# Writing hid in place in PSUM, and mixing the L2 weights on GpSimd

## The diff under test

`hid` is no longer an SBUF tile. VectorE writes it over the up product in the PSUM bank it reads, and `hid_hi` and `hid_lo` are made from that bank. The bank is held until `hid_lo` is made, so there are three up banks; the gate product has one bank left, and its next product waits for gelu of the step before. The L2 mixing leaves VectorE: GpSimd makes all 2 x 8 products in two operations of 1,024 columns, folds them in three and applies the mask in one, after it has split weight set 2 and before it splits set 3. The products use the buffers of `silu` and `hid3`, which the tail needs later. The tail's banks are assigned anew.

```diff
--- before.py
+++ after.py
@@ -41,7 +41,7 @@
     TOP = 2
     LORA_SCALE = 32.0 / R
     ROUTE_SCALE = 1.0 / 12
-    assert D == P and E * R == P and E == 8
+    assert D == P and E * R == P and E == 8 and E * P == HC * S and B == 2
 
 
     BLOCKS = [(0, 0), (0, 1)] + [(1 + TOP * b + k, b) for b in range(B) for k in range(TOP)]
@@ -51,13 +51,14 @@
     LAG = 2
     GATE, UP, DOWN = range(3)
     RING = 3
+    UPS = 3
 
     WARM_BEFORE_X, WARM_AFTER_X = 4, 2
     ROUTE_STEPS = 5
     FOLDS = [P >> k for k in range(1, P.bit_length())]
+    GROUP_FOLDS = [E >> k for k in range(1, E.bit_length())]
     EXPERT = 2
-    MIX = 3
-    PREP = MIX + E + 1
+    PREP = 12
     PAIR = 2
     OUT_PARTS = B * J // PAIR
     X1_STEP = PREP + 10
@@ -94,7 +95,6 @@
         w_hi = sb("w_hi", [P, SETS, 3, I], F32R)
         w_lo = sb("w_lo", [P, SETS, 3, I], F32R)
         gelu = sb("gelu", [P, 2, S])
-        hid = sb("hid", [P, RING, S])
         hid_hi = sb("hid_hi", [P, RING, S], F32R)
         hid_lo = sb("hid_lo", [P, RING, S], F32R)
 
@@ -129,16 +129,18 @@
         ug_bias = sb("ug_bias", [P, B, 2 * HC])
         x1_hi = sb("x1_hi", [P, B, S], F32R)
         x1_lo = sb("x1_lo", [P, B, S], F32R)
-        silu = sb("silu", [P, HC, S])
-        hid3 = sb("hid3", [P, HC, S])
+        scratch = sb("scratch", [P, 2, HC * S])
+        silu = scratch[:, 0, :].rearrange("p (c s) -> p c s", c=HC)
+        hid3 = scratch[:, 1, :].rearrange("p (c s) -> p c s", c=HC)
+        mix_prod = scratch[:, :, :].rearrange("p b (g t) -> p b g t", g=E)
         hid3_hi = sb("hid3_hi", [P, B, HC, S], F32R)
         hid3_lo = sb("hid3_lo", [P, B, HC, S], F32R)
         result = gelu
         zeros = sb("zeros", [P, P], F32R)
         table_scratch = sb("table_scratch", [P, 4])
 
-        gate_ps = [ps("gate_ps0"), ps("gate_ps1")]
-        up_ps = [ps("up_ps0"), ps("up_ps1")]
+        gate_ps = ps("gate_ps")
+        up_ps = [ps(f"up_ps{k}") for k in range(UPS)]
         acc_ps = [ps("acc_ps0"), ps("acc_ps1")]
         work_ps = [ps("work_ps0"), ps("work_ps1")]
 
@@ -196,12 +198,12 @@
 
         def tail_banks(u, c):
 
-            return {(0, 0): work_ps, (0, 1): (up_ps[0], gate_ps[0]),
-                    (1, 0): (acc_ps[1], gate_ps[1]), (1, 1): work_ps}[u, c]
+            return {(0, 0): work_ps, (0, 1): (up_ps[1], up_ps[2]),
+                    (1, 0): (acc_ps[1], up_ps[0]), (1, 1): work_ps}[u, c]
 
         def out_bank(u, k):
 
-            return ((acc_ps[0], up_ps[1]), (up_ps[0], gate_ps[0]))[u][k][:, :].rearrange("p (j m d) -> p j m d", j=PAIR, m=2)
+            return ((acc_ps[0], gate_ps), (up_ps[1], up_ps[2]))[u][k][:, :].rearrange("p (j m d) -> p j m d", j=PAIR, m=2)
 
         block = ctx.enter_context(nc.Block())
 
@@ -282,6 +284,22 @@
                 nc.gpsimd.tensor_tensor(w_lo[:, s, m, :], w_raw[:, s, m, :], f32(w_hi[:, s, m, :]),
                                         ALU.subtract).then_inc(w_lo_ready[s][m], 1)
 
+            def mix():
+
+                pool.wait_ge(l2_in, 16 * 2)
+                for b in range(B):
+                    nc.gpsimd.tensor_tensor(mix_prod[:, b, :, :], mix_w[:, :, :],
+                                            cond_all[:, b, :].unsqueeze(2).to_broadcast([P, E, P]),
+                                            ALU.mult).then_inc(mix_step, 1)
+                for fold, half in enumerate(GROUP_FOLDS):
+                    pool.wait_ge(mix_step, B + fold)
+                    nc.gpsimd.tensor_tensor(mix_prod[:, :, 0:half, :], mix_prod[:, :, 0:half, :],
+                                            mix_prod[:, :, half:2 * half, :], ALU.add).then_inc(mix_step, 1)
+                pool.wait_ge(mix_step, B + len(GROUP_FOLDS))
+                nc.gpsimd.tensor_tensor(mix_acc[:, :, :], mix_prod[:, :, 0, :],
+                                        mask_sb[:, :].unsqueeze(1).to_broadcast([P, B, P]),
+                                        ALU.mult).then_inc(masked_ready, 1)
+
             split_weight(0, DOWN)
             for m in range(3):
                 split_weight(1, m)
@@ -295,6 +313,7 @@
             nc.gpsimd.tensor_copy(b1_wide[:, :], b1_col[:, 0:1].to_broadcast([P, P])).then_inc(b1_wide_ready, 1)
             for m in range(3):
                 split_weight(2, m)
+            mix()
             for s in range(3, SETS):
                 for m in range(3):
                     split_weight(s, m)
@@ -404,14 +423,14 @@
                 act.wait_ge(gate_ready, n + 1)
                 if n >= 2:
                     act.wait_ge(hid_ready, n - 1)
-                nc.scalar.activation(gelu[:, n % 2, :], gate_ps[n % 2][:, :], ACT.Gelu_apprx_tanh).then_inc(gelu_ready, 1)
+                nc.scalar.activation(gelu[:, n % 2, :], gate_ps[:, :], ACT.Gelu_apprx_tanh).then_inc(gelu_ready, 1)
 
             def hid_high(n):
 
                 act.wait_ge(hid_ready, n + 1)
                 if n >= RING:
                     act.wait_ge(down_done, n - RING + 1)
-                nc.scalar.activation(hid_hi[:, n % RING, :], hid[:, n % RING, :], ACT.Copy).then_inc(hid_hi_ready, 1)
+                nc.scalar.activation(hid_hi[:, n % RING, :], up_ps[n % UPS][:, :], ACT.Copy).then_inc(hid_hi_ready, 1)
 
             for n in range(STEPS):
                 gelu_gate(n)
@@ -492,29 +511,9 @@
             shared_lo(UP, P, I)
             shared_hi(DOWN, 0, I)
 
-            def mix(g):
-
-                for b in range(B):
-                    y = cond_all[:, b, g:g + 1]
-                    if g == 0:
-                        dve.wait_ge(l2_in, 16 * 2)
-                        op = nc.vector.tensor_scalar(mix_acc[:, b, :], mix_w[:, g, :], y, None, ALU.mult)
-                    else:
-                        dve.wait_ge(mix_step, B * (g - 1) + b + 1)
-                        op = nc.vector.scalar_tensor_tensor(mix_acc[:, b, :], mix_w[:, g, :], y, mix_acc[:, b, :],
-                                                            ALU.mult, ALU.add)
-                    op.then_inc(mix_step, 1)
-
             def prepare(n):
                 if 1 <= n <= ROUTE_STEPS:
                     route_weights(n - 1)
-                if MIX <= n < MIX + E:
-                    mix(n - MIX)
-                if n == MIX + E:
-                    dve.wait_ge(mix_step, B * E)
-                    nc.vector.tensor_tensor(mix_acc[:, :, :], mix_acc[:, :, :],
-                                            mask_sb[:, :].unsqueeze(1).to_broadcast([P, B, P]),
-                                            ALU.mult).then_inc(masked_ready, 1)
 
             def leave_work_banks(n):
 
@@ -561,13 +560,13 @@
                 dve.wait_ge(hid_hi_ready, n)
                 if n >= RING:
                     dve.wait_ge(down_done, n - RING + 1)
-                nc.vector.tensor_copy(hid_hi[:, n % RING, :], hid[:, n % RING, :]).then_inc(hid_hi_ready, 1)
+                nc.vector.tensor_copy(hid_hi[:, n % RING, :], up_ps[n % UPS][:, :]).then_inc(hid_hi_ready, 1)
 
             def hid_low(n):
                 dve.wait_ge(hid_hi_ready, n + 1)
                 if n >= RING:
                     dve.wait_ge(down_done, n - RING + 1)
-                nc.vector.tensor_tensor(hid_lo[:, n % RING, :], hid[:, n % RING, :], f32(hid_hi[:, n % RING, :]),
+                nc.vector.tensor_tensor(hid_lo[:, n % RING, :], up_ps[n % UPS][:, :], f32(hid_hi[:, n % RING, :]),
                                         ALU.subtract).then_inc(hid_lo_ready, 1)
 
             def split_x1(u):
@@ -617,16 +616,17 @@
             def hidden(n):
 
                 s, b, c = step_parts(n)
+                up = up_ps[n % UPS][:, :]
                 dve.wait_ge(gelu_ready, n + 1)
                 dve.wait_ge(up_ready, n + 1)
                 if s == 0:
-                    op = nc.vector.tensor_tensor(hid[:, n % RING, :], up_ps[n % 2][:, :], gelu[:, n % 2, :], ALU.mult)
+                    op = nc.vector.tensor_tensor(up, up, gelu[:, n % 2, :], ALU.mult)
                 else:
                     k = (s - 1) % TOP
                     if n == B * C:
                         dve.wait_ge(route_step, B + ROUTE_STEPS)
-                    op = nc.vector.scalar_tensor_tensor(hid[:, n % RING, :], up_ps[n % 2][:, :], w_route[:, b, k:k + 1],
-                                                        gelu[:, n % 2, :], ALU.mult, ALU.mult)
+                    op = nc.vector.scalar_tensor_tensor(up, up, w_route[:, b, k:k + 1], gelu[:, n % 2, :],
+                                                        ALU.mult, ALU.mult)
                 op.then_inc(hid_ready, 1)
 
             for n in range(STEPS):
@@ -687,12 +687,14 @@
                 s, b, c = step_parts(n)
                 xT = (xT_hi[:, b, :], xT_lo[:, b, :])
                 cols = slice(c * P, (c + 1) * P)
-                for m, banks, read, done in ((GATE, gate_ps, gelu_ready, gate_ready), (UP, up_ps, hid_ready, up_ready)):
-                    dst, w = banks[n % 2][:, :], (w_hi[:, s, m, cols], w_lo[:, s, m, cols])
```

(17 more changed lines are left out.)

## The program it belongs to

```python
# L0: two of eight experts and a shared one
w, sel = top_k(softmax(cond), 2); w = w / w.sum()
x = x + sum_e w_e * ((gelu(x @ gate_e) * (x @ up_e)) @ down_e) + shared(x)      # 128 -> 512 -> 128
# L1
x = x + x @ W_base.T + b_base + 2 * lora(x, cond, As, Bs)
# L2: eight 128x128 weights, mixed for each batch
w_bot = einsum('bg,got->bot', cond, weight * mask)
x = x + einsum('bnt,bot->bno', x, w_bot) + bias
# L3: the expert is argmax(cond)
x = x + (silu(x @ Wu.T + bu) * (x @ Wg.T + bg)) @ Wd.T + bd
```

## The kernel as it stood

| | before |
|---|---|
| time, median of 3 runs (lowest to highest) | 84.14 us (83.28 to 84.58) |
| the profiled execution: its time, its span | 84.68 us, 82.6 us |
| granted TensorE clock | 0.997 |
| TensorE matmul busy | 74.4 us, 90% |
| VectorE busy | 64.4 us, 78% |
| ScalarE busy | 47.7 us, 58% |
| GpSimd busy | 30.5 us, 37% |
| TensorE waiting for hid_lo of VectorE | 2.3 us in 6 waits, at matmul starts |
| chain that ended last | TensorE 62%, VectorE 22%, issue 5%, DMA 4% |

### One profiled run, no edit

How to read it: one execution, slowest core, us unless ns; L and a number is a source line. 1 busy time by engine, 2 the same in 40 slices (tenths; PEclk the granted TensorE clock), 3 DMA queues, 4 the chain that set the end, 5 groups by cost and what they waited for, 6 DMA issues and landing times.

```text
span 82.6 us, 1190 instructions
## 1 busy us (share of the span) xinstructions
PE 74.4 (90%) x338; PEld 58.6 (71%) x338; DVE 64.4 (78%) x120; ACT 47.7 (58%) x86; POOL 30.5 (37%) x44
## 2 busy tenths in 40 slices
PE   4949999997877999999999999999999999999920
PEld 4607888884564567666878888888888888889920
DVE  0049769699999999999676575899669998758970
ACT  6078277787626756565951855557747791663200
POOL 3000502779960566542660004999900000004100
PEclk9999999999999999999999999999999999999998
DMA  0685699998569700000000000000000000000033
GB/s 13 127 313 186 152 270 223 277 311 247 161 245 288 249 0 8 0 4 0 0 0 0 0 0 0 8 0 0 0 0 0 0 0 0 0 0 0 0 127 127
DMA packets 9909, 6.89 MB, mean 83 GB/s; under 512 B 2480, under 2 KB 8496, under 8 KB 9904
## 3 DMA queue, kind: packets, MB, share of 16 engines
q1 hardware_dynamic: 9904, 6.83, 28.0%
HBM read 6.30 MB, written 0.52 MB: 83 GB/s over the span
## 4 chain that ended last, share of the span: by engine, by line
PE 62%; DVE 22%; issue 5%; DMA 4%; SPq 1%; DVEq 1%
DVE hid_lo L570 7%; DVE mix_acc L504 6%; PE gate_ps L698 5%; PE acc_ps L722 5%; PE gate_ps L701 5%; PE gate_ps L704 5%; PE up_ps L704 5%; PE up_ps L698 5%; PE up_ps L701 5%; DMA w_raw<-_L_cond_shared_gate_dram 4%; PE acc_ps L717 4%; PE acc_ps L719 4%; DVE hid L628 3%; DVE hid L623 3%; PE up_ps L812 2%
## 5 line engine op out<-in xcount | busy, mean ns | idle before, releaser
L282 POOL TENSOR_TENSOR w_lo<-w_raw,w_hi 128x512 fp32r<-128x512 f32 x13 | 17.2, 1324 | 22.2 <-ACT w_hi L341 14.5
L407 ACT ACTIVATE gelu<-gate_ps 128x512 f32<-128x512 f32 x24 | 14.4, 599 | 18.8 <-PE gate_ps L704 18.8
L570 DVE TENSOR_TENSOR hid_lo<-hid,hid_hi 128x512 fp32r<-128x512 f32 x24 | 22.0, 921 | 0.0
L628 DVE SCALAR_TENSOR_TENSOR hid<-up_ps,w_route,gelu 128x512 f32<-128x512 f32 x16 | 11.9, 747 | 6.0 <-PE up_ps L704 5.0
L414 ACT ACTIVATE hid_hi<-hid 128x512 fp32r<-128x512 f32 x23 | 14.4, 624 | 0.4 <-DVE hid L623 0.4
L722 PE MATMUL acc_ps<-hid_lo,w_hi 128*128 128x512 f32 x24 | 10.4, 433 | 2.3 <-DVE hid_lo L570 2.3
L698 PE MATMUL gate_ps<-xT_hi,w_hi 128*128 128x512 f32 x24 | 10.9, 454 | 1.3 <-DVE w_hi L468 1.3
L701 PE MATMUL gate_ps<-xT_hi,w_lo 128*128 128x512 f32 x24 | 9.7, 405 | 0.0
L704 PE MATMUL gate_ps<-xT_lo,w_hi 128*128 128x512 f32 x24 | 9.7, 404 | 0.0
L698 PE MATMUL up_ps<-xT_hi,w_hi 128*128 128x512 f32 x24 | 9.7, 403 | 0.0
L704 PE MATMUL up_ps<-xT_lo,w_hi 128*128 128x512 f32 x24 | 9.6, 401 | 0.0
(11 more groups left out here) (148 smaller groups left out, 134.6 us busy)
## 6 DMA issues: line engine op xcount, KB each, us to landing
w_raw<-n_L_cond_skill_gate_dram SPq DMA_DIRECT2D x4, 256.0 KB, 3.8
w_raw<-in_L_cond_skill_up_dram SPq DMA_DIRECT2D x4, 256.0 KB, 4.0
w_raw<-n_L_cond_skill_down_dram SPq DMA_DIRECT2D x4, 256.0 KB, 4.4
mix_w<-in_L_cond_weight_dram SPq DMA_DIRECT2D x1, 512.0 KB, 3.9
out_dram<-gelu SPq DMA_DIRECT2D x4, 128.0 KB, 1.8
x_tok<-in_x_dram SPq DMA_DIRECT2D x2, 128.0 KB, 2.2
w_raw<-_L_cond_shared_gate_dram SPq DMA_DIRECT2D x1, 256.0 KB, 3.7
w_raw<-in_L_cond_shared_up_dram SPq DMA_DIRECT2D x1, 256.0 KB, 3.9
```

Source lines behind the costliest of these rows:

```text
L282: nc.gpsimd.tensor_tensor(w_lo[:, s, m, :], w_raw[:, s, m, :], f32(w_hi[:, s, m, :]), ALU.subtract).then_inc(w_lo_ready[s][m], 1)
L407: nc.scalar.activation(gelu[:, n % 2, :], gate_ps[n % 2][:, :], ACT.Gelu_apprx_tanh).then_inc(gelu_ready, 1)
L570: nc.vector.tensor_tensor(hid_lo[:, n % RING, :], hid[:, n % RING, :], f32(hid_hi[:, n % RING, :]), ALU.subtract).then_inc(hid_lo_ready, 1)
L628: op = nc.vector.scalar_tensor_tensor(hid[:, n % RING, :], up_ps[n % 2][:, :], w_route[:, b, k:k + 1], gelu[:, n % 2, :], ALU.mult, ALU.mult)
```

## On the chip

Run time went down by 4.2%.

| | before | after |
|---|---|---|
| time, median of 10 runs (lowest to highest) | 84.57 us (83.28 to 85.74) | 80.41 us (79.90 to 81.13) |
| profiled execution: time, span | 84.68 us, 82.6 us | 80.52 us, 78.0 us |
| ratio after to before, 95% interval | | 0.9575, 0.9508 to 0.9642 |

The account below looks back on a forecast made before the run. The prediction took VectorE to bound steps 5 to 13: -4.4 us there, +0.2 us for gelu in step 2, +0.3 to +0.6 us for the mixing, in sum -3.7 us, from 84.14 to 80.5 us, range 79.5 to 82.0 us.

Parts of the forecast that it names:

- Where the limit was: Steps 5 to 13: VectorE bounds the kernel, 21.17 us against 16.8 us of TensorE work, so 4.4 us are lost.
- `hid_lo` out of the wait: VectorE, each step: with its first input in PSUM, hid_lo stops waiting for GpSimd and takes about 0.69 us.
- The single gate bank: Step 2: one bank for the gate product makes the step wait for gelu, estimated +0.2 us.
- TensorE waiting for the mixing: GpSimd mixing, about 11.5 us, ends at 37.0 us; TensorE wants it at about 36.7: +0.3 to +0.6 us.
- the price of 3.0 ns a product column: GpSimd's mixing: 2,048 product columns were priced at 3.0 ns each.
- The folds and the mask: GpSimd's mixing: 1,792 fold columns at 2.5 ns, counted with products and mask in about 11.5 us.
- The sum: Whole kernel: all terms together give -3.7 us, from 84.14 to 80.5 us.
- The way to the other side: VectorE slower writing PSUM in place, or GpSimd's mixing some 3 us longer: about 83.2 us; chance within 2% 0.10.

## Afterwards

### Why the prediction held, and where it missed

**The main cause.** In steps 5 to 12 VectorE, which set the pace, stood still in SBUF-only operations while GpSimd split expert weights. With only those twelve splits left out the same eight steps took 16.72 us instead of 21.17 us; with only the splits cut into quarters, 18.26 us, and the kernel 81.49 us instead of 84.38 us. The change takes both kinds of waiting operation out of the way: `hid_lo` reads PSUM (681 ns instead of 921 ns) and the mixing is on GpSimd itself. The eight steps fell to 16.47 us, which is TensorE's own pace of 2.04 us a step and 0.15 us of transposes, and the kernel fell from 84.57 to 80.41 us.

**Where the limit was: right.** The prediction put a loss of 4.4 us between step 5 and step 13, as the difference to eight steps of 2.07 us and 0.2 us of transposes. Measured: 4.70 us, at 2.04 us a step. The 0.3 us between the two is size only: the prediction's own row of a step at TensorE's pace said 2.04 us, and it summed with 2.07 us.

**`hid_lo` out of the wait: right.** The prediction took `hid_lo`, with both inputs in SBUF, to wait for GpSimd, and `hid`, with one input in PSUM, not to. It read this from a single step, in which `hid_lo` ended 0.55 us after GpSimd's split and `hid` ran beside that split in 0.74 us. Its forecast of 0.69 us for `hid_lo` from PSUM was met by 681 ns. With the in-place half alone `hid_lo` was 680 ns and the kernel took 81.23 us. The Trainium skill, page "SBUF — State Buffer", section "Who interferes with whom", says that a VectorE instruction with two SBUF inputs contends with a GpSimd instruction that reads SBUF, and one with at most one SBUF input, outside the two-port modes, does not. The traces agree: 1.23 us against 0.74 us beside a split before, and 0.68 us beside a product after. The traces have one kind more that waited: `w_stop`, four columns times a constant, has a single SBUF input and took 0.93 us beside a split, ending 0.03 us after it; without the expert splits it took 0.17 us. Whether it ran in a two-port mode no trace shows.

**The halves do not add up, and the prediction did not say so.** It gave 4.4 us for both together. Alone, the in-place half won 3.07 us of the eight steps and the mixing half 3.80 us, together more than the 4.70 us that lay above TensorE's pace: each brought VectorE near that pace, and there the gain is capped. Which half is worth more in the whole kernel is open: the in-place half took 81.23 us (80.38 to 81.56), the mixing half 82.52 us with a wide spread (80.31 to 83.35). In the profile of the mixing half's slowest run a `hid_lo` still in SBUF took up to 1.97 us beside GpSimd's long folds, and the steps behind step 13 were 1.05 us longer.

**The single gate bank: right in size.** With one bank for the gate product, TensorE has to wait for gelu in step 2, and the prediction's estimate for that was +0.2 us. There, behind the wait for gelu, two starts of matmuls lie 0.35 and 0.34 us apart instead of 0.23 us, in all 0.23 us.

**TensorE waiting for the mixing: mis-sized.** The prediction had about 11.5 us of mixing on GpSimd, ready at about 37.0 us, and a wait of 0.3 to 0.6 us, as TensorE would want it at 36.7 us. The mixing took 9.25 us (25.77 to 35.02), and TensorE, which came to it at 36.96, did not wait. The step that failed is the price of 3.0 ns a product column. It came from two bias products with a mean of 1,536 ns for 512 columns, and one of the two had itself waited for a `hid_lo`: 1,767 against 1,304 ns. In the kernel after both take 1,304 ns, 2.55 ns a column, and a mixing product takes 1,900 ns for 1,024 columns, 1.9 ns a column. So the wait explains 0.45 ns of the 1.1 ns. The rest goes with another form of operand: a mixing product multiplies 128 columns in a row by one value, a bias product multiplies each by its own. No run tries that alone. The folds and the mask came out as priced: 4.60 us for 1,792 columns, and 0.74 us.

**The sum.** 4.4 - 0.2 - 0.5 = 3.7 us was forecast, 80.5 us from a median of 84.14 us in three runs. By the traces the span fell by 4.70 - 0.28 + 0.18 = 4.6 us, by the medians of ten runs the time fell by 84.57 - 80.41 = 4.2 us. Against these the forecast gain was 0.5 to 0.9 us short, mainly by the wait of 0.5 us that did not come and the 0.3 us of the eight steps. The median of before from three runs was low by 0.43 us. The two errors nearly cancel, so it is luck that 80.41 us lies so near 80.5 us. How far the gain was short is itself unsure: the ratio of 0.9575 makes it 3.6 us (3.0 to 4.2 us by its interval), and the 4.6 us are of one profile of each kernel.

**The way to the other side**, a VectorE slower at writing PSUM in place or a mixing some 3 us longer than its columns say, did not come: writing `hid` over PSUM cost 10 to 12 ns an operation, and GpSimd's mixing was shorter than its price, not longer.

### What to carry to other kernels

When VectorE and GpSimd work side by side, sort VectorE's operations by where their inputs lie: one that read PSUM ran on here (`hid_lo` took 675 to 683 ns in all 24 steps), one that had all its operands in SBUF could last as long as the GpSimd operation beside it, even with four columns and a single input. Such a wait is counted as busy time, so compare the shortest with the mean duration of a group; if they differ, look at what GpSimd did. Three cures were measured here, in order of effort: cut GpSimd's operations small (2.9 us less by the medians, without moving anything), leave one operand in PSUM, or move the work itself; and do not put long GpSimd operations beside VectorE operations that still read only SBUF.

### What the runs showed of the hardware

- The wait goes both ways. In the kernel before, a bias product of GpSimd took 1,767 ns beside a `hid_lo` and 1,304 ns without; in the kernel with only the mixing moved the splits took 1,531 ns on average, against 1,294 ns after. In quarters they took 570 ns each on average and 447 ns at least. The Trainium skill, page "Trainium Architecture — The Big Picture", section "What this means for kernel authors", calls the pair of ports that VectorE and GpSimd share an exclusive lock and not a split of bandwidth. The traces agree: `w_norm` with four columns took 1.03 us and ended 0.02 us after the split.
- GpSimd's product took 1.9 ns a column where one value is repeated over 128 columns in a row (1,900 ns for 1,024 columns), and 2.55 ns where it changes from column to column (1,304 ns for 512 columns). Its sum of two full operands took 2.35 ns (2,404 ns for 1,024 columns).
- VectorE's copy of `hid` to `hid_hi` of the last step took 0.43 us from SBUF and 0.69 us from PSUM, while the operations with two inputs took the same from either (681 ns from PSUM, 682 ns from SBUF beside a quiet GpSimd).
- The start-up varies between profiles of the same work. TensorE's 512-column matmuls start 0.43 us apart at first, the pace of 1.2 GHz (512 / 0.43 is 1.19 columns a ns), and 0.23 us apart later, near that of 2.4 GHz. The quicker pace began at about 7.4 us in the kernel without the expert splits, at about 10.2 us in the kernel before and at about 12.4 us in the one with only the mixing moved, though the granted clock reads 1.00 from 6 us on in all three. In the last two step 2 then began at 11.43 and 12.48 us, and step 5 at 17.60 and 18.65 us: their whole difference was there by step 2. In the kernel after, the granted clock read 0.50 from 8 to 10 us and 0.78 from 10 to 12 us. What decides the moment was not tried.
